# A feature network on one core: eight opening steps staged in place of four, and PSUM seeded for the last pass

### What does this kernel compute?

```
w           = einsum('bpf,mf->bpm', features, W_ft) + b_ft    # features (1024,2,5128), W_ft (512,5128)
accumulator = stm * w                                         # stm (1024,2,1)
l1_x        = clip(accumulator, 0, 1).reshape(1024, 1024)
l2_x        = clip(l1_x @ W1.T + b1, 0, 1)                    # W1 (32,1024)
y           = l2_x @ W2.T + b2                                # W2 (1,32)
```

### Which lines change?

STAGED goes from 4 to 8. The first four staged feature blocks stay where they were, the other four lie in the last places of the T blocks in `xs`, which are filled later. The order becomes A0 A1 A2 B0 A3 B1 A4 B2 A5 B3 A6 B4 A7 B5 B6 B7, then A8 B8 and so on. The loads of B6 and B7 wait for the steps whose places they take. The first loads of weights and features change queues.

For the last pass ScalarE writes P1 plus bias into PSUM banks 0 to 3, between the drains of the third pass, and the pass accumulates onto it with no start. At the end VectorE multiplies by stm straight from PSUM and clips. The first layer of each closing bank is done in four matmuls of 128 columns that accumulate onto add_halves's bank, and the last move through `part` goes; the order of the small matmuls changes.

```diff
-STAGED = 4
+STAGED = 8
+STAGED_HOME = 4
-OPEN_HALVES = ((0, 0), (1, 0), (2, 0), (0, 1), (3, 0), (1, 1), (2, 1), (3, 1)) + tuple(
+OPEN_HALVES = ((0, 0), (1, 0)) + tuple(
+    half for g in range(2, STAGED) for half in ((g, 0), (g - 2, 1))) + (
+    (STAGED - 2, 1), (STAGED - 1, 1)) + tuple(
     (g, pos) for g in range(STAGED, OPEN) for pos in range(2))
...
+        def open_x(g):
+            return open_early[:, g, :] if g < STAGED_HOME else open_late[:, g - STAGED_HOME, :]
...
-            sp.dma_start(open_x[:, 0, 0:BANK], x_p[0, :, 0, 0:BANK]).then_inc(open_x_loaded[0], 16)
+            sp.dma_start(open_w[:, 0, :], w_p[0, :, 0, :]).then_inc(open_w_loaded[0], 16)
...
+                    if g >= RAW:
+                        sp.wait_ge(step_done, g - RAW + 1)
...
+            def seed(b):
+                sc.wait_ge(drained, 16 + b + 1)
+                nc.scalar.activation(sums[:, b, :], c_all[0][:, b * BANK:(b + 1) * BANK], ACT.Identity,
+                                     bias=b_ft_col[:, b // 2:b // 2 + 1]).then_inc(seeded, 1)
...
+                        if 1 <= b <= 4:
+                            seed(b - 1)
...
-                nc.vector.scalar_tensor_tensor(out=c_all[0][:, cols], in0=sums[:, b, :],
-                                               scalar=b_ft_col[:, b // 2:b // 2 + 1], in1=c_all[0][:, cols],
-                                               op0=ALU.add, op1=ALU.add).then_inc(last_sum, 1)
-                dve.wait_ge(last_sum, 2 * b + 1)
-                nc.vector.tensor_tensor(c_all[0][:, cols], c_all[0][:, cols],
-                                        stm_all[:, 0, (b % 2) * BANK:(b % 2 + 1) * BANK], ALU.mult)\
-                    .then_inc(last_sum, 1)
+                nc.vector.scalar_tensor_tensor(out=c_all[0][:, cols], in0=sums[:, b, :], scalar=1.0,
+                                               in1=stm_all[:, 0, (b % 2) * BANK:(b % 2 + 1) * BANK],
+                                               op0=ALU.mult, op1=ALU.mult).then_inc(last_sum, 1)
...
                         if b == 0:
-                            add_halves(0, 1)
+                            add_halves(0, 1, True)
+                        if b == 1:
+                            add_halves(1, 0, False)
                         if b == 2:
-                            second_layer(0, 1)
+                            first_layer_of_bank(0)
+                first_layer_of_bank(1)
+                second_layer(0, 1)
+                first_layer_of_bank(2)
+                first_layer_of_bank(3).then_inc(l1_summed, 1)
+                second_layer(1, 0)
...
+            def first_layer_of_bank(b):
+                m, c = divmod(b, PERSP)
+                pe.wait_ge(act_ready, 3 + b + 1)
+                for q in range(Q):
+                    mm = nc.tensor.matmul(sums[q * L1:(q + 1) * L1, 7, 0:QB], w1_sb[:, c * UT + m, :],
+                                          c_all[0][:, b * BANK + q * QB:b * BANK + (q + 1) * QB],
+                                          start=False, stop=b == 3, skip_group_check=True)
+                return mm
...
-            for m in range(2):
-                for c in range(PERSP):
-                    pe.wait_ge(act_ready, 3 + m * 2 + c + 1)
-                    q = (c * 2 + m) * L1
-                    mm = nc.tensor.matmul(sums[q:q + L1, 5, :], w1_sb[:, c * UT + m, :],
-                                          c_all[0][:, (m * 2 + c) * BANK:(m * 2 + c + 1) * BANK],
-                                          start=False, stop=True)
-            mm.then_inc(l1_full, 1)
-            add_halves(1, 0)
-            second_layer(1, 0)
```

More of the change, by code:

```diff
@@ L98, in feature_net @@
         c_all = [c_early[:, 0, :], c_early[:, 1, :], c_late[:, 0, :], c_late[:, 1, :]]
-        open_x = sb("open_x", [P, STAGED, COLS], at=c_at)
+        open_early = sb("open_early", [P, STAGED_HOME, COLS], at=c_at)
+        late_at = xs_at + 4 * (TST + K_PAIRS - STAGED + STAGED_HOME) * COLS
+        open_late = sb("open_late", [P, STAGED - STAGED_HOME, COLS], at=late_at)
         xr_raw = sb("xr_raw", [P, COLS], at=c_at)
@@ L103, in feature_net @@
         xr = sb("xr", [P, COLS], F32R)
+        wr = sb("wr", [P, 4, MH], F32R)
         open_w = sb("open_w", [P, STAGED, MH], at=xr_at)
-        wr = sb("wr", [P, 4, MH], F32R)
         stm_at = xs_at + 4 * (TST + 4) * COLS
@@ L141, in feature_net @@
         drained = sem("drained")
+        seeded = sem("seeded")
         idle_zeroed = sem("idle_zeroed")
@@ L220, in _ @@
         def _(sp):
-            sp.dma_start(open_x[:, 0, 0:BANK], x_p[0, :, 0, 0:BANK]).then_inc(open_x_loaded[0], 16)
-            sp.dma_start(open_x[:, 0, BANK:COLS], x_p[0, :, 0, BANK:COLS]).then_inc(open_x_loaded[STAGED], 16)
+            sp.dma_start(open_w[:, 0, :], w_p[0, :, 0, :]).then_inc(open_w_loaded[0], 16)
+            sp.dma_start(open_x(0)[:, BANK:COLS], x_p[0, :, 0, BANK:COLS]).then_inc(open_x_loaded[STAGED], 16)
             for g, pos in OPEN_HALVES[1:2 * STAGED]:
@@ L226, in _ @@
                         sp.dma_start(open_w[:, g, :], w_p[g, :, 0, :]).then_inc(open_w_loaded[g], 16)
-                    sp.dma_start(open_x[:, g, :], x_p[g, :, 0, :]).then_inc(open_x_loaded[g], 16)
+                    sp.dma_start(open_x(g), x_p[g, :, 0, :]).then_inc(open_x_loaded[g], 16)
                 else:
-                    sp.dma_start(ws[:, raw_w(g) + 1, :], w_p[g, :, 1, :]).then_inc(w_loaded[g], 16)
-                    sp.dma_start(ws[:, KEPT + g, :], w_p[g, :, 2, :]).then_inc(s_loaded[g], 16)
-                    sp.dma_start(xs[:, TST + g, :], x_p[g, :, 1, :]).then_inc(t_loaded[g], 16)
+                    if g >= RAW:
+                        sp.wait_ge(step_done, g - RAW + 1)
+                    n = slot(g)
+                    sp.dma_start(ws[:, raw_w(g) + 1, :], w_p[g, :, 1, :]).then_inc(w_loaded[n], 16)
+                    sp.dma_start(ws[:, KEPT + g, :], w_p[g, :, 2, :]).then_inc(s_loaded[n], 16)
+                    sp.dma_start(xs[:, TST + g, :], x_p[g, :, 1, :]).then_inc(t_loaded[n], 16)
             for g in range(STAGED, STEPS):
@@ L300, in open_half @@
                     if g == 0:
-                        nc.scalar.activation(x_hi[:, 0, 0, 0:BANK], open_x[:, 0, 0:BANK], ACT.Copy)\
+                        nc.scalar.activation(x_hi[:, 0, 0, 0:BANK], open_x(0)[:, 0:BANK], ACT.Copy)\
                             .then_inc(open_hi, 1)
                         sc.wait_ge(open_x_loaded[STAGED], 16)
-                        nc.scalar.activation(x_hi[:, 0, 0, BANK:COLS], open_x[:, 0, BANK:COLS], ACT.Copy)\
+                        nc.scalar.activation(x_hi[:, 0, 0, BANK:COLS], open_x(0)[:, BANK:COLS], ACT.Copy)\
                             .then_inc(open_hi, 1)
                     else:
-                        nc.scalar.activation(x_hi[:, g % HI, 0, :], open_x[:, g, :], ACT.Copy).then_inc(open_hi, 1)
+                        nc.scalar.activation(x_hi[:, g % HI, 0, :], open_x(g), ACT.Copy).then_inc(open_hi, 1)
                 elif pos == 0:
@@ L356, in drain @@
                             .then_inc(drained, 1)
-            for g in range(2):
-                sc.dma_start(open_w[:, g, :], w_p[g, :, 0, :]).then_inc(open_w_loaded[g], 16)
+                        if 1 <= b <= 4:
+                            seed(b - 1)
+            sc.dma_start(open_x(0)[:, 0:BANK], x_p[0, :, 0, 0:BANK]).then_inc(open_x_loaded[0], 16)
+            sc.dma_start(open_w[:, 1, :], w_p[1, :, 0, :]).then_inc(open_w_loaded[1], 16)
             for n, (g, pos) in enumerate(OPEN_HALVES):
@@ L387, in open_low @@
                 if pos == 0 and g < STAGED:
-                    w_src, x_src = open_w[:, g, :], open_x[:, g, :]
+                    w_src, x_src = open_w[:, g, :], open_x(g)
                 elif pos == 0:
@@ L420, in sums_of @@
                         dve.wait_ge(x_loaded[n], x_count(g))
-                    b11 = open_x[:, g, :] if staged else xs[:, j, :]
+                    b11 = open_x(g) if staged else xs[:, j, :]
                     nc.vector.tensor_tensor(xs[:, TST + k, :], xs[:, TST + k, :], b11, ALU.subtract)\
@@ L531, in _ @@
                 dve.wait_ge(bank_full, 7 * PASSES + b + 1)
-                nc.vector.scalar_tensor_tensor(out=c_all[0][:, cols], in0=sums[:, b, :],
-                                               scalar=b_ft_col[:, b // 2:b // 2 + 1], in1=c_all[0][:, cols],
-                                               op0=ALU.add, op1=ALU.add).then_inc(last_sum, 1)
-                dve.wait_ge(last_sum, 2 * b + 1)
-                nc.vector.tensor_tensor(c_all[0][:, cols], c_all[0][:, cols],
-                                        stm_all[:, 0, (b % 2) * BANK:(b % 2 + 1) * BANK], ALU.mult)\
-                    .then_inc(last_sum, 1)
-                dve.wait_ge(last_sum, 2 * b + 2)
+                nc.vector.scalar_tensor_tensor(out=c_all[0][:, cols], in0=sums[:, b, :], scalar=1.0,
+                                               in1=stm_all[:, 0, (b % 2) * BANK:(b % 2 + 1) * BANK],
```

(31 more changed lines are left out.)

### Where does the old version spend its time?

One profiled execution on the slowest core, in us unless ns is written; L12 is line 12 of the kernel. 1 busy time (PEld: TensorE's weight loads), 2 busy tenths in 40 slices (PEclk: granted clock), 3 DMA queues, 4 the chain that ended last, 5 costly groups with the idle time before them and its releaser, 6 DMA issues.

```text
span 404.4 us, 4671 instructions
## 1 busy us (share of the span) xinstructions
PE 397.4 (98%) x1770; PEld 322.7 (80%) x1770; DVE 349.9 (87%) x343; ACT 193.4 (48%) x194; POOL 12.8 (3%) x32
## 2 busy tenths in 40 slices
PE   8989999999999999999999999999999999999995
PEld 6868888888888888888888888888888888888851
DVE  3999999999999999999995799998888755996335
ACT  5456655744485444444443844444444467444200
POOL 1000037000000000000000000000000000000000
PEclk9999999999999999999999999999999999999999
DMA  8999989987776766777416799866677786870000
GB/s 271 396 398 399 319 265 214 371 281 272 254 248 229 230 240 234 255 261 245 146 56 237 267 361 353 334 240 238 234 256 241 220 254 195 255 232 34 2 0 1
DMA packets 30326, 96.39 MB, mean 238 GB/s; under 512 B 3768, under 2 KB 9920, under 8 KB 25056
## 3 DMA queue, kind: packets, MB, share of 16 engines
q1 hardware_dynamic: 29392, 95.18, 68.1%
q0 software_dynamic: 624, 0.66, 0.9%
q10 hardware_dynamic: 288, 0.26, 0.2%
HBM read 96.08 MB, written 0.00 MB: 238 GB/s over the span
## 4 chain that ended last, share of the span: by engine, by line
PE 92%; DVE 3%; DMA 2%; ACT 1%; issue 1%; SPq 0%; DVEq 0%
PE sums L551 89%; DMA open_x<-x_p 2%; DVE xs L422 1%; ACT x_hi L318 1%; PE sums L613 1%; PE sums L657 1%; DVE x_lo_home L399 1%; DVE ws L412 0%; DVE c_early L532 0%; DVE c_early L536 0%; ACT x_hi L307 0%; PE sums L697 0%; DVE c_early L540 0%; PE sums L665 0%; PE sums L671 0%
## 5 line engine op out<-in xcount | busy, mean ns | idle before, releaser
L551 PE MATMUL sums<-x_hi,w_hi 128*128 128x512 f32 x560 | 172.3, 391 | 1.1 <-ACT x_hi L318 1.1
L551 PE MATMUL sums<-x_hi,w_lo 128*128 128x512 f32 x560 | 171.1, 389 | 0.0
L551 PEld LDWEIGHTS sums<-x_hi,w_hi 128*128 128x128 f32 x560 | 105.1, 188 | 25.1 <-ACT x_hi L318 1.9
L551 PEld LDWEIGHTS sums<-x_hi,w_lo 128*128 128x128 f32 x560 | 105.1, 188 | 21.9
L551 PE MATMUL sums<-x_lo_home,w_hi 128*128 128x512 f32 x384 | 117.6, 389 | 0.0
L332 ACT ACTIVATE x_hi<-xs 128x2048 fp32r<-128x2048 f32 x58 | 110.7, 1909 | 5.0 <-DVE xs L439 3.2
L327 ACT ACTIVATE w_hi<-ws 128x512 fp32r<-128x512 f32 x58 | 36.8, 635 | 151.0 <-PE sums L551 148.4
L448 DVE TENSOR_TENSOR x_lo_home<-xs,x_hi 128x2048 fp32r<-128x2048 f32 x40 | 91.5, 2286 | 6.8 <-ACT x_hi L332 6.8
L551 PEld LDWEIGHTS sums<-x_lo_home,w_hi 128*128 128x128 f32 x384 | 72.1, 188 | 15.0
L445 DVE TENSOR_TENSOR w_lo<-ws,w_hi 128x512 fp32r<-128x512 f32 x58 | 39.8, 686 | 11.2 <-ACT w_hi L327 11.0
L432 DVE TENSOR_TENSOR xs<-xs 128x2048 f32<-128x2048 f32 x20 | 45.7, 2283 | 0.0
(11 more groups left out here) (74 smaller groups left out, 171.3 us busy)
## 6 DMA issues: line engine op xcount, KB each, us to landing
xs<-x_p SPq DMA_DIRECT2D x40, 1024.0 KB, 5.6
xs<-x_p SPq DMA_DIRECT2D x56, 512.0 KB, 7.1
ws<-w_p SPq DMA_DIRECT2D x56, 256.0 KB, 3.4
ws<-w_p SPq DMA_DIRECT2D x44, 128.0 KB, 5.0
open_x<-x_p SPq DMA_DIRECT2D x3, 512.0 KB, 6.3
stm_all<-stm SPq DMA_DIRECT2D x1, 1024.0 KB, 7.3
open_x<-x_p SPq DMA_DIRECT2D x2, 256.0 KB, 4.3
open_w<-w_p ACTq DMA_DIRECT2D x2, 128.0 KB, 4.0
```

The costliest lines, as they stand in the source:

```text
L551: return nc.tensor.matmul(sums[:, bank, :], w[:, m * P:(m + 1) * P], x[:, c * BANK:(c + 1) * BANK], start=start, stop=stop, skip_group_che ...
```

### What were the times without the change?

| | |
|---|---|
| median of 3 runs | 406.46 us |
| profiled execution | 406.2 us, span 404.4 us |
| PE busy | 397.4 us (98%) |
| DVE busy | 349.9 us (87%) |
| ACT busy | 193.4 us (48%) |
| PE in the chain that ended last | 92% |
| one piece of that chain, from 26.84 us | 866 matmuls of line 551 in 196.59 us |
| granted TensorE clock | 0.9 or more in every slice |
| DMA from 5 to 40 us | 382 to 400 GB/s |

### What happened to the run time?

The kernel needs nearly the same time, 0.42% less.

The changed kernel takes 404.75 us, the median of 6 runs (404.58 to 405.34), beside 406.56 us for the kernel before; the ratio is 0.9958, with a 95% interval of 0.9945 to 0.997. It is faster by 1.8 us, where 3.2 us were forecast; 404.75 lies above the range of 402.3 to 404.6.

What follows compares the result with a forecast made beforehand. TensorE was taken to bound the kernel nearly everywhere, with gains only where it waits. Opening 0.5, behind the last bank 2.5 and between the banks 0.15 sum to 3.2 us won: 403.3 us, range 402.3 to 404.6.

Steps and rivals of the forecast that it cites:

- the opening: Half-by-half first steps: four more pairs, each winning VectorE 0.14 us, remove about half of TensorE's two waits, 0.5 us won.
- the seeds: Third pass's drains: four added ScalarE operations of some 0.65 us fit in ScalarE's slack and cause no wait.
- The closing: After the last bank, multiply (0.70 us) and long way (1.83) go: 2.5 us won; between banks 0.1 or 0.2.
- The transfers: Opening: A halves loaded ahead delay B blocks, 1 us wait in each of four pairs, 407.8 us; slower had chance 0.01.

### Why was the prediction wrong: the opening, forecast to gain, lost time at its end?

The main cause: the first 12 steps are done half by half, and from step 12 on VectorE splits both halves of a step at once. The longer staging leaves four unstaged steps, whose A halves are not done ahead, in place of eight in front of this first whole step, and VectorE starts on that step's rest parts (x_lo) 2.27 us later than before (72.44 us against 70.17), while TensorE arrives 0.47 us earlier. TensorE waits 1.53 us there. With the new opening alone the kernel took 407.61 us, 1.1 us more than the kernel before (406.49 us, the median of 17 executions in that comparison); with the seeds and the new closing alone it took 403.73, 2.76 us less. The forecast had 0.5 us won for the first and 2.65 for the second.

**The closing: right.** The forecast took the multiply (0.70 us) and the long way through the 512-column matmul and the move through `part` (1.83 us) off the end, with 0.47 us for the new small matmuls in the place of the old ones: 2.5 us behind the last bank and 0.1 to 0.2 between the banks. The trace has 2.61 behind it (from 5.49 to 2.88) and 0.06 between, less than forecast (from the first closing matmul to the last bank's first VectorE operation, 8.52 us before, 388.81 to 397.33, and 8.46 after, 390.61 to 399.07). The four matmuls with 32 output columns each show as eight records that together last 0.47 us in the chain, as forecast from add_halves. The Trainium skill's TensorEngine Tiling (Array Packing), section When to Use Tiling, gives a left operand 32 columns wide 4x column tiling; the overlapping records agree (eight of them, of 284 ns on average, lie within 0.43 us).

**The seeds: right.** Four more ScalarE operations of some 0.7 us lie in the drains of the third pass, and TensorE waits for none of them: between 330 and 350 us no wait of PE is in the trace.

**The transfers: no loss.** The forecast's way to slower was that A halves loaded ahead bring the B blocks late. Between 9 and 75 us the trace after has no wait of VectorE for a transfer; all its waits there are for ScalarE's rounding.

**The opening: the sum stopped too early.** The forecast compared VectorE's 5.30 us with TensorE's 5.44 per staged pair of halves, and 3.82 with 2.72 for the B halves in a row; four more pairs at 0.14 us each were to win about 0.5 us at the waits of the last staged B halves. That part held as a sum. From the last such wait in the kernel before (B3, until 26.84 us) to that in the kernel after (B7, until 48.11) there are 21.27 us for eight halves, where TensorE needs 21.76: 0.49 us won, and 0.47 of it is there when TensorE reaches step 12. It did not come as half of the waits going: those listed fell from 1.1 to 0.8 us. Nor is the match good to a few hundredths, for in the five kernels with the new opening the wait of B7 ended between 47.91 and 48.29 us. The step that failed is the next one: that the change could matter only where TensorE waited before, so that this was the whole of the opening. What lies behind B7, where TensorE had no wait in the trace before, was put at nothing, and it cost 1.53 us and the restart. Two things there were left out.

- The unstaged opening steps are VectorE's time to get ahead. There the order is another (`if pos if g < STAGED else not pos: sums_of(g)` chooses it): the sums of B are made ahead of A's split, so ScalarE rounds B while VectorE splits A. In a staged step the sums come right before B's split, and VectorE stands for about 0.45 us until x_hi is rounded. The waits of VectorE between 9 and 75 us in the kernel after show eight of these, on line 330, one for each staged B half:

```profile
DVE x_lo_home L418 <- ACT x_hi L330: 2.7, 6, 0.5
...
DVE x_lo_early L418 <- ACT x_hi L330: 0.9, 2, 0.5
```

  Before, there were four (between 9 and 73 us):

```profile
DVE x_lo_home L399 <- ACT x_hi L318: 1.8, 4, 0.5
```

  An unstaged step takes VectorE 4.75 us and gains 0.69 on TensorE's 5.44; a staged one takes 5.30 and gains 0.14. Whether staged steps would gain as much with the sums made earlier was not tried.
- The turn to whole steps spends that lead. Ahead of the first whole step's split VectorE makes the sums of two steps one after the other (at 68.23 and 70.03 us in the kernel after, 1.80 apart), and then an x_lo of 2.29 us, not 1.22.

The account closes. In both kernels VectorE has no lead at the last staged B half, where TensorE still waits 0.8 us for x_hi, which ScalarE rounds right behind VectorE's sum; what it has at step 12 it has won in the unstaged steps. Before, x_lo of step 12 was ready at 72.46 and needed at 73.67, 1.2 us of margin. Four unstaged steps fewer are 4 x 0.69, 2.8 us; 1.2 less 2.8 is a lack of 1.6 us, and the wait is 1.53. The four more staged steps won some 0.14 us each at the one place and gave up 0.69 each at the other.

**What shows it.** The kernel before, with nothing changed but the opening cut from 12 to 8 steps, got a wait of 1.43 us at its first whole step and took 408.12 us, 1.6 us more than the kernel before. The changed kernel with the opening drawn out to 16 steps, and the three subtractions for the remainder left out so that they could not stand in the way, lost the wait and took 403.1 us; the same omission with 12 steps took 404.81. With the subtractions in place, and moved to steps 17 to 19, 16 steps took 404.96 us: the wait at the first whole step was gone, and two of 0.52 and 0.62 us came at the turn of the second pass. So the lead can be built by more unstaged steps, but the remainder's work has to go where it does not eat it; where that is was not tried.

**Not the durations.** VectorE's operations cost the same in both traces (1.22 us for 1024 elements, 2.29 for 2048). The Trainium skill's VectorE: DVE Perf Modes, in its section on the TRN2 errata, has (N+151)/0.96 ns for an fp32 tensor_tensor add; worked out from it, an estimate for the two sizes is 1224 and 2291 ns. The rows, subtractions here, agree with 1220 and 2286 ns. What changed is the order and the waits between the operations.

### What carries over to other kernels?

When two engines run at nearly the same pace, follow the lead of one over the other through all stages to the end, as a running margin: a wait that is cut in one stage only moves unless the lead is still there when the next costly place comes. "PE does not wait in this stretch" does not mean that the stretch has nothing to give or to lose; eight unstaged steps without a wait were building a lead that the next stage needed. And an experiment that lengthens a stage should leave every other piece of work where it was, or take it out together with a control.

### What did the runs show that was not expected?

VectorE's busy share misled. Between 30 and 60 us of the kernel before it read 100%, which looks like an engine at its limit; but in its unstaged steps, all from 28 us to the first whole step, it was gaining 0.69 us a step on TensorE. The lead is seen only by comparing the start of one operation with the start of the matmul that needs it.
